# Four-layer graph attention: layer norm of the next graph's rows taken one row tile per step over eight steps, not two per step over four

## The diff under test

Steps are counted here from the start of a graph, and those from 16 on are the first of the graph after it. The tiles of graphs 1 to 7 were measured in steps 18 to 21 and normalised in 19 to 22, two each. Now they are measured one a step in steps 12 to 19 (`input_tile`) and normalised one a step in 13 to 20. The calls of `deviate` on GpSimd move along. The tiles of graph 0 stay as they were (`first_input`).

```diff
+def input_tile(unit):
+    g, i = divmod(unit + HALF, UNITS)
+    return TILES * (g + 1) + i if i < TILES and 0 <= g and g + 1 < BATCH else None
...
                 for p in passes:                                   # GpSimd
                     if pre_norm:
                         for work in (first_work(p + 2), second_work(p + 2)):
-                            if work and work[0] == "turn":
+                            if work and work[0] == "turn" and work[1] < TILES:
                                 deviate(work[1])
+                        if input_tile(p) is not None:
+                            deviate(input_tile(p))
                     n = output_tile(p + 1)
...
+                def first_input(work):
+                    return work[1] if work and work[0] == "turn" and work[1] < TILES else None
...
                 for p in passes:                                   # VectorE
                     half, item = 2 * GROUP * p, GROUP * p
-                    norm_input(first_work(p + 1))
+                    norm_input(first_input(first_work(p + 1)))
                     center_row(output_tile(p - 1))
                     copy_half(dve, nc.vector.tensor_copy, half + 1, s_copied_dve)
                     least(item + 3)
                     low_heads(output_tile(p))
-                    measure_input(first_work(p + 2))
+                    measure_input(first_input(first_work(p + 2)))
+                    norm_input(input_tile(p - 1))
                     finish(second_work(p))
                     copy_half(dve, nc.vector.tensor_copy, half + 3, s_copied_dve)
...
                     add_output(output_tile(p))
-                    measure_input(second_work(p + 2))
+                    measure_input(first_input(second_work(p + 2)))
+                    measure_input(input_tile(p))
                     scale_row(output_tile(p - 1))
-                    norm_input(second_work(p + 1))
+                    norm_input(first_input(second_work(p + 1)))
```

More of the change, by code:

```diff
@@ L779, in finish, with measure_input @@
                         nc.vector.tensor_tensor(to, source, of.bitcast(F32), ALU.subtract).then_inc(s_side_free, 1)
-                def measure_input(work):
-                    if not pre_norm or work is None or work[0] != "turn":
+                def first_input(work):
+                    return work[1] if work and work[0] == "turn" and work[1] < TILES else None
+                def measure_input(n):
+                    if not pre_norm or n is None:
                         return
-                    n = work[1]
                     wait_for_x(dve, n)
@@ L787, in measure_input, with norm_input @@
                                  moments[:, n % TILES, :], s_stats, n, s_moments)
-                def norm_input(work):
-                    if not pre_norm or work is None or work[0] != "turn":
+                def norm_input(n):
+                    if not pre_norm or n is None:
                         return
-                    n = work[1]
                     x = x_in[:, n % INPUT_RING, :]
```

## The computation

```python
b, s, d = x.shape
residual = x
nx = _ln(x, ln1_g, ln1_b)                      # mean and variance over the 256 features
q = (nx @ wq + bq).reshape(b, s, H, HD).transpose(0, 2, 1, 3)   # 8 heads of 32; k, v alike
bias = jnp.where(adj_matrix > 0, 0.1 * edge_attr_matrix * adjf, -jnp.inf)[:, None]
scores = jnp.einsum('bhqd,bhkd->bhqk', q, k) / np.sqrt(HD) + bias
attn = jax.nn.softmax(scores, axis=-1)
out = jnp.einsum('bhqk,bhkd->bhqd', attn, v)
x1 = residual + (out @ wo + bo)                # then an MLP, and three more attention layers
```

## The kernel as it stood

| | |
|---|---|
| time, median of 3 runs | 3994.74 us (3994.68 to 3995.46) |
| profiled execution | 3994.6 us, span 3992.5 us |
| TensorE matmul busy | 3864.2 us, 97% |
| VectorE busy | 3062.9 us, 77% |
| ScalarE busy | 2681.3 us, 67% |
| GpSimd busy | 1823.4 us, 46% |

### One profiled run, no edit

How to read it: one execution, slowest core, us unless ns; L and a number is a source line. 1 busy time by engine, 2 the same in 40 slices (tenths; PEclk the granted TensorE clock), 3 DMA queues, 4 the chain that set the end, 5 groups by cost and what they waited for, 6 DMA issues and landing times. The chain is left out here.

```text
span 3992.5 us, 99953 instructions
## 1 busy us (share of the span) xinstructions
PE 3864.2 (97%) x39008; PEld 3368.9 (84%) x39008; DVE 3062.9 (77%) x6268; ACT 2681.3 (67%) x5110; POOL 1823.4 (46%) x1365
## 2 busy tenths in 40 slices
PE   7999999999998999999999999997999999999998
PEld 5788888888886998889898989896888888888886
DVE  6788888888877776566666666665788888888888
ACT  5898998998996322233333333332999998998997
POOL 8648548548541111166666666665123123123121
PEclk9999999999998999999999999998999999999999
DMA  5324324323322112033333333333333333433320
GB/s 142 82 74 105 96 75 105 98 76 102 91 60 67 43 43 84 30 108 100 94 97 97 95 97 94 97 109 120 82 90 94 94 92 93 100 87 91 94 76 28
DMA packets 191972, 349.85 MB, mean 88 GB/s; under 512 B 29713, under 2 KB 133521, under 8 KB 191505
## 3 DMA queue, kind: packets, MB, share of 16 engines
q1 hardware_dynamic: 187856, 339.13, 30.3%
q10 hardware_dynamic: 3648, 4.33, 0.4%
HBM read 200.75 MB, written 41.94 MB: 61 GB/s over the span
## 5 line engine op out<-in xcount | busy, mean ns | idle before, releaser
L745 DVE CUSTOM_DVE_ANT_0 l_probs<-l_scores,l_penalty 128x1024 f32<-128x1024 f32 x1024 | 1238.5, 1218 | 59.8 <-PE l_turned L572 41.4
L928 ACT ACTIVATE l_probs<-l_probs,l_row_min 128x1024 f32<-128x1024 f32 x1024 | 1187.1, 1159 | 58.1 <-DVE l_row_min L745 41.1
L572 PE MATMUL l_turned<-shared_ident,l_probs 128*128 128x128 f32 x8192 | 1088.5, 275 | 15.1 <-DVE l_probs_t L721 7.9
L572 PEld LDWEIGHTS l_turned<-shared_ident,l_probs 128*128 128x128 f32 x8192 | 921.5, 141 | 183.1 <-issue 99.6
L721 ACT COPY l_probs_t<-l_turned 128x512 f32<-128x512 f32 x1536 | 848.7, 589 | 74.1 <-PE l_turned L572 72.3
L551 PE MATMUL l_scores<-l_k_stack,l_q_stack 96*128 96x512 f32 x2048 | 704.1, 431 | 28.8 <-DVE l_row_min L745 14.7
L1473 POOL TENSOR_SCALAR l_penalty<-shared_part_low 128x1024 f32<-128x1024 int32 x128 | 467.6, 3653 | 364.9 <-DVE l_row_min L1661 286.0
L591 PE MATMUL l_summed<-l_probs_t,l_values 128*32 128x128 f32 x16384 | 500.3, 274 | 1.5 <-ACT l_probs_t L721 1.5
L721 DVE COPY l_probs_t<-l_turned 128x512 f32<-128x512 f32 x512 | 352.2, 688 | 183.8 <-PE l_turned L572 180.4
L1612 ACT ACTIVATE l_probs<-l_probs,l_row_min 128x1024 f32<-128x1024 f32 x128 | 147.5, 1152 | 500.4 <-DVE l_row_min L1661 500.4
L122 POOL TENSOR_SCALAR l_moments<-l_moments 128x1 f32<-128x1 f32 x256 | 77.4, 302 | 885.1 <-DVE l_moments L117 884.5
(11 more groups left out here) (219 smaller groups left out, 7924.6 us busy)
## 6 DMA issues: line engine op xcount, KB each, us to landing
l_penalty<-adj SPq DMA_DIRECT2D x128, 512.0 KB, 3.7
shared_part_low<-adj SPq DMA_DIRECT2D x128, 512.0 KB, 3.8
l_k_stack<-shared_part_high SPq DMA_DIRECT2D x256, 128.0 KB, 2.4
l_q_stack<-shared_part_high SPq DMA_DIRECT2D x240, 128.0 KB, 2.4
l_k_stack<-shared_part_low SPq DMA_DIRECT2D x128, 128.0 KB, 2.4
shared_part_high<-after SPq DMA_DIRECT2D x16, 1024.0 KB, 7.0
after<-l_result SPq DMA_DIRECT2D x128, 128.0 KB, 3.7
l_q_stack<-shared_part_low SPq DMA_DIRECT2D x120, 128.0 KB, 2.4
```

Source lines behind the costliest of these rows:

```text
L572: op = nc.tensor.transpose(turned[half % 2][:, j * P:(j + 1) * P], probs[:, item % RING, k * P:(k + 1) * P], ident[:])
L745: nc.vector.tensor_tensor_reduce(out=probs[:, item % RING, :], in0=scores[item % 2][:], in1=penalty[:, tile, :], scale=1.0, scalar=3.0e38, ...
L928: nc.scalar.activation(probs[:, item % RING, :], probs[:, item % RING, :], ACT.Exp, bias=row_min[:, head:head + 1], scale=-1.0, accum_out= ...
```

## Expected

TensorE was taken to set the pace where the change acts, VectorE in steps normalising two tiles. Late deviations cost 42 us, relief returned 14 us, net plus 28 to 30 us: 4025 us, range 4000 to 4050 us.

## Measured

The edit cost 1.2% of the run time.

| | before | after |
|---|---|---|
| time, median | 3995.10 us (4 runs, 3994.68 to 3997.79) | 4042.47 us (4 runs, 4040.70 to 4047.39) |
| ratio | | 1.0118, 95% interval 1.0103 to 1.0133 |
| span of the profiled execution | 3992.5 us | 4038.8 us |
| TensorE matmul busy | 3864.2 us | 3872.4 us |
| VectorE busy | 3062.9 us | 3099.3 us |

What follows compares the result with a forecast made beforehand.

Steps and rivals of the forecast that it cites:

- The main cause: GpSimd between graphs: deviations move from behind the eight penalties to between them, without slack; loss 6 us a graph.
- The size of the delay: Sixth deviation on GpSimd ends near 392.4 us, while VectorE wants it at 385.3 us in step 18: 7.1 us late.
- One allowance: VectorE's idle time of 1.04 us before a copy that TensorE needs swallows about one microsecond of each graph's delay.
- The number of graphs: Seven graphs each lose 6 us to late deviations, 42 us in all.
- The relief: Steps 19 to 22, without two measures and two norms each, give back 0.5 us each: 2 us a graph, 14 us.
- The strongest other way: TensorE's work in hand swallows the stalls, only steps 19 to 22 gain: 3981 us; chance of over 0.2% faster 0.12.

Runs made afterwards that it cites:

- the kernels with the lighter GpSimd: The kernels before and after the change, each without the penalty operation that turns the adjacency into 0 or -1: 3992.84 and 3998.50 us.

## Looking back

### Why the prediction was right, and which terms were off

**The main cause, as forecast: the deviations were put into a list on GpSimd that had no slack.** In the steps between two graphs GpSimd makes one penalty tile in about 10.7 us, residual rows included, for each step of mostly 9.2 to 9.9 us. The change put six deviations of nearly 0.9 us into that run, and a wait of 3.41 us for the first tile's moments. VectorE norms each tile one step later, ahead of minima and copies that TensorE needs, so it then goes at GpSimd's pace. With no deviations on GpSimd and no wait for them, the norms left where the change put them, the kernel took 3986.2 us instead of 4042.5. With one penalty operation of 3.6 us left out of both kernels, the changed one was 5.7 us over the unchanged one instead of 47.

**The size of the delay was right.** The prediction added up the list and put the end of the sixth deviation at 392.4 us, 7.1 us too late for VectorE. In the changed kernel it ended at 403.58 us in a graph that began its step 12 10.88 us later, so at 392.7 us on the old scale. Part of this closeness is luck: step 12 began at about 325 us and not at 326, and its moments came over a microsecond later within it than forecast. One allowance failed: that about 1 us of each graph's delay would vanish in VectorE's idle time. A graph lost 6.9 us (157.7 against 150.8). GpSimd's list had no gap of over 0.1 us from the first deviation to the sixth, so idle time of VectorE in between could not shorten it.

**The number of graphs was off.** The sum was seven graphs by 6 us, 42 us. Six graphs lost 41.5 us in all. The seventh set of tiles is prepared during the start-up and the first graph, which lost 4.8 and 0.9 us; in the start-up VectorE waited 9.0 us for one deviation. That the six graphs come out at the forecast 42 us is chance: one graph fewer, and 0.9 us more for each.

**The relief was not there, and this is the term that was mis-sized.** The prediction gave back 2 us a graph, 14 us in all, because VectorE was busy 9.15 of 9.25 us in a step that normed two tiles. It measured 0: those four steps sum to 34.30 us before and 34.32 us after, and to 34.33 us with no wait for GpSimd at all. VectorE's busy time there fell from 33.82 to 30.74 us, and TensorE's stayed at 34.07 and 34.05 us. One step did fall by the forecast 0.5 us (9.24 to 8.75 us), but another rose by 0.6 us (8.17 to 8.75 us). A full VectorE did not mean that it set the pace: TensorE was as full beside it. (With measures and deviations moved and the norms put back, the four steps took 34.00 us, the only sign of a relief.) Without this term the forecast would have been 4037 us. The forecast of 4025 us was low by 17 us; the range of 4000 to 4050 us held.

**The strongest other way did not come.** It was that the stalls are swallowed and only the relief counts, 3981 us. With the stalls taken away the kernel did take 3986.2 us and, with the norms also in a form that GpSimd does not stretch, 3982.4 us, but not for that reason: the gain came from the first graph, 159.0 to 146.6 and 145.0 us. In the unchanged kernel the second graph's deviations stood behind the first graph's own penalties, and VectorE waited 8.2 us there for them.

**A mechanism that the prediction lacked turned out not to be the cause.** Norms that run beside a penalty take up to 1.98 us instead of 0.4 us. It looks like a large part of the loss, some 4 us a graph by the lengths of the norms. But with the norm in a form that took at most 0.54 us the kernel took 4043.4 us, no less than the changed one: the sixth deviation still came 58 us after the first, and most of what the norms saved went into a subtraction of two tiles that now ran beside penalties (40.1 us in six graphs, 26.2 in the changed kernel). That held operations of any kind are not the main part shows in the kernels with the lighter GpSimd: the changed one had as much stretching over six graphs (28.0 us against 28.8 in the full changed kernel), and its six graphs took 12.8 us longer than before instead of 41.5.

**Nor was it the norms alone that paid.** With the norms put back to their old steps and the deviations left between the penalties, the kernel took 4019.5 us. VectorE then waited 1.83 us a graph for a residual row that stands behind the same penalties, and a subtraction of 0.42 us took 2.08 us beside one; the two steps concerned grew by 2.2 and 1.4 us.

### What to carry to other kernels

Before a small operation is moved on an engine that works in order, add up that engine's list over the stretch it moves into, and ask when the last piece of it that somebody waits for comes out. An engine at 46% over the whole run can be without a gap for 54 us. When such a list is late, taking away the wait that the profile names can leave half of the loss at the next consumer, and cutting a stretched operation short may gain nothing. And an engine that is full over some steps gives nothing back when relieved, if another is full beside it.

### What the runs showed of the hardware that was not expected

**VectorE operations held by GpSimd.** A norm of 0.4 us took 1.98 us (358.49 to 360.47 us) beside a penalty operation that ran from 358.38 to 360.32 us, and, with the norms put back to their old steps, a subtraction of two tiles in SBUF took 2.08 us instead of 0.42, ending at 367.16 us behind a penalty operation that ended at 366.88. A form of the norm that subtracts the mean and also sums what it writes never took over 0.54 us among the same penalties. The Trainium skill, "SBUF — State Buffer", section "Who interferes with whom", says that `copy` and `tensor_scalar`, other than the form that writes out its accumulator, can run in a mode on a pair of ports shared with GpSimd, and that the first to issue then has the pair for the whole instruction. It also says that a VectorE operation with two SBUF inputs contends with a GpSimd operation that reads SBUF. The three numbers agree.

**The clock fell, and no cost of it is seen.** In step 17 of each of the six later graphs TensorE sat idle for 2.22 to 2.24 us. In five of them its granted clock was half soon after, the 1.2 GHz level; in the fifth graph it was not, so the same idle time went with either. TensorE's operation after the idle time in the second graph, then stretches (us, busy time of matmuls, weight loads, VectorE, ScalarE and GpSimd with counts, granted clock as a share of full speed, DMA share, GB/s):

```profile
393.81 0.66 PE L581 MATMUL l_turned<-shared_ident,l_probs 128*128 128x128 f32 x4 [2.23 <-DVE l_probs_t L730]
```

```profile
394.00:395.00 1.00, 0.99 (x7) 0.55 (x6) 1.00 (x3) 0.49 (x2) 0.99 (x1) 0.99 0.96 209
395.00:396.00 1.00, 1.00 (x3) 0.70 (x4) 1.00 (x2) 1.00 (x2) 0.92 (x1) 0.50 0.83 193
...
399.00:400.00 1.00, 1.00 (x7) 0.79 (x6) 0.26 (x2) 0.40 (x1) 0.92 (x2) 1.00 0.08 16
...
704.01:715.75 11.74, 9.51 (x121) 7.79 (x116) 8.52 (x17) 8.77 (x18) 11.15 (x9) 1.00 0.60 135
715.75:727.38 11.63, 9.93 (x125) 8.32 (x120) 10.03 (x20) 8.68 (x17) 4.70 (x6) 1.00 0.08 24
```

In the fifth graph (last two lines, its steps 17 and 18) the clock stayed at 1.00. Step 17 took 11.74 us there, not 13.35, but step 18 took 11.63, not 10.26, and the graph lasted 157.9 us like its neighbours (157.6 and 157.9). TensorE was faster and waited the longer, which fits GpSimd's list as what set the end.
